# A decoder layer on one core: slot places of the last token block by one-hot products, additions straight into the output, another order of the first stage

## Chip, cores and metric

One core of one Trainium2 chip. The metric is the device time of one execution in microseconds (us), the median of several executions. Lower is better.

## What is computed

The input is x, 2048 tokens of 256 numbers, and a context of 1601 rows. Three residual steps follow one another:

```python
x = x + attn(layernorm(x))            # gated linear attention, 16 heads, chunks
x = x + xattn(layernorm(x), ctx, ctx) # softmax attention over the 1601 context rows
x = x + ffn(layernorm(x))             # 16 experts, each token goes to its best 4
```

The last step is, for one token: logits to 16 experts, the best four, a softmax over these four, and the weighted sum of four experts' outputs:

```python
topv, topi = jax.lax.top_k(logits, 4)
w = softmax(topv)
hidden = gelu(x @ w1[e].T + b1[e])
out = sum over the four e of w[e] * (hidden @ w2[e].T + b2[e])
```

## The kernel before, in words

Everything is float32, but for the parts of keys and queries. Each engine has one hand-written program, its order is the order of the calls, and engines wait for each other on semaphores. The kernel has three stages.

**First stage (lines 153 to 803), linear attention in four blocks of 512 tokens (`NB` = 4).** SP issues all loads in one row (lines 238 to 248). Ahead of the loop over the blocks PE does, for block 0, the layer norm's mean and variance (`mean(0)`, `variance(0)`, lines 603 to 615) and the attention keys (`keys(0, 0)` and `keys(0, 1)`), and for the cross attention the projected context keys of four quarters of 416 context rows (`context_keys(i)`, line 719) and their lengths (`key_lengths(i)`, line 728). ACT turns every quarter into keys and squares (line 389), DVE takes the largest length (`longest_key`, line 543). PE's loop begins with `queries(0, 0)` (line 763) and waits ahead of it for all four largest lengths (`pe.wait_ge(k_lmax, NB)`, line 754). In parallel the exponentials of block 0's keys (`exp_keys`, ACT line 340) are copied by 32 small DMAs from SP (`doubled_keys`, line 225), multiplied on POOL by the rotation table (`rotated_keys`, line 269), and PE's `scores(0, 0)` (line 660) waits for all four of them. POOL then spreads the values (line 281) and splits the context keys into three bfloat16 parts (`key_parts`, line 284).

**Second stage (lines 1307 to 1846), cross attention.** 4 blocks times 52 steps of products on PE (lines 1734, 1745) and exponentials on ACT (line 1446). Beside the steps of block i the routing of block i-1 is done: logits, best four, weights and, for each of its 4 x 128 tokens and 4 choices, a slot (`residual_rows`, `best`, `choice`, `entries` on DVE, lines 1522 to 1609). Slots are grouped by expert; a slot's number is 128 * column + row, column 0 to 255. POOL writes the pair (token number, weight) of each choice into its slot in DRAM, `slot_rows`, with one indirect DMA per 128 tokens and choice: 16 for each block (lines 1374 to 1377). The routing of the last block has nothing beside it. After its 16 scatters have landed SP reads the whole table into the tile `slots` (line 1347). The residual rows of each block are stored in a DRAM tensor `y_rows` (line 1365), its normalised rows in `xn_rows`.

From the counts DVE computes which expert and which column each of 79 tiles of 128 slots has (lines 1653 to 1686); PE turns these into rows on its way (`tile_rows`, line 1873). SP then loads the weights of the first two tiles' experts where these are not expert 0 (lines 1339 to 1345, loads with a condition), and only behind them in its order the table of slots (lines 1346, 1347).

**Third stage, 79 tiles (`TILES`).** POOL gathers the tile's tokens (`gather`, line 1382); PE turns them, multiplies with w1 (line 1861) and w2 (line 1869), ACT does the gelu (line 1474), DVE adds the bias and multiplies by the weight (lines 1697, 1699), and POOL adds the 128 rows to `y_rows` by an indirect DMA that accumulates (`add`, line 1391); an addition waits until the one before has landed. Slots that nobody took hold a token number of 2048 and above, whose rows in `y_rows` are spare. Ahead of the first tile PE does four products without use (`idle_products(4)`, line 1880). At the end SP copies `y_rows` to the output (lines 1354 to 1356).

The lines below are the ones that say how the last additions and the copy hang together:

```python
sp.wait_ge(s_add, 16 * TILES)
sp.dma_start(d["out"].rearrange("o n c -> (o n) c"), y_rows[0:N]).then_inc(out_done, 16)
sp.wait_ge(out_done, 16)
```

## Time and profile before

| | |
|---|---|
| median of 3 runs | 1306.72 us (1305.41 to 1309.56) |
| the profiled execution, its own time | 1309.25 us |
| its span, first to last instruction | 1307.5 us |
| mean granted clock of TensorE | 0.973 |
| PE busy | 1231.3 us, 94% of the span |
| ACT, DVE, POOL busy | 669.5, 418.1, 373.5 us |

A row of the timeline names the engine, the line of the kernel, the operation, what it writes <- what it reads, the shape and how many instructions are merged in it; the bracket holds how long the engine was idle before and who released it. A float32 product stands in the rows as two MATMUL records. PEld is the load of PE's weights. "SPq" is a DMA issue on SP's queue: its duration is the issue, not the transfer. The granted clock is 1.00 at 2.4 GHz and 0.50 at 1.2 GHz.

### The profile page before, as it was taken

The page shows a single profiled execution, that of the slowest core. Times are in us where ns is not written, and L with a number is a line of the kernel's source. Part 1 is how long each engine was busy: PE and PEld are TensorE (multiplying, and loading weights), DVE is VectorE, ACT ScalarE, POOL GpSimd, SP SyncE. Part 2 cuts the span into 40 slices and gives each one's busy share as a digit, 9 for nine tenths or more (in the row PEclk, how much of TensorE's full clock was granted, in tenths as well). Part 3 has the DMA queues.
Part 4 walks back from the last instruction along what each step waited for, and adds up shares of the span by engine and source line. Part 5 has one row for each costly group of instructions (what it writes and reads, how often), then busy time and mean ns, then how long its engine had stood idle before and what let it go on. Part 6 is the DMA issues. An engine that isn't in the chain of part 4 may idle for free.

```text
span 1307.5 us, 29863 instructions
## 1 busy us (share of the span) xinstructions
PE 1231.3 (94%) x10812; PEld 827.8 (63%) x10812; DVE 418.1 (32%) x840; ACT 669.5 (51%) x1218; POOL 373.5 (29%) x402
## 2 busy tenths in 40 slices
PE   6899999999999999999972999999999999999995
PEld 2456556433333333333331999999999999999994
DVE  2688776831133224323531111111111111111110
ACT  3432442599989989989950333333333333333331
POOL 1332330000002221030165334333333333333331
PEclk9899989999999999999985999999999999999998
DMA  6111111840001001000052746557225621526223
GB/s 239 41 34 49 36 48 38 188 107 14 22 19 46 14 22 36 29 14 18 18 210 98 260 131 200 177 154 242 55 32 136 194 40 32 169 64 201 32 36 81
DMA packets 51125, 116.85 MB, mean 89 GB/s; under 512 B 11522, under 2 KB 34642, under 8 KB 43714
## 3 DMA queue, kind: packets, MB, share of 16 engines
q1 hardware_dynamic: 32676, 90.73, 21.3%
q0 software_dynamic: 18368, 24.98, 10.1%
q8 instruction: 58, 0.95, 0.3%
q14 instruction: 23, 0.19, 0.0%
HBM read 203.98 MB, written 23.07 MB: 174 GB/s over the span
## 4 chain that ended last, share of the span: by engine, by line
PE 73%; ACT 2%; issue 2%; DVE 2%; POOL 1%; DMA 1%; POOLq 0%; DVEq 0%; ACTq 0%
PE psum L1861 22%; PE psum L1869 21%; PE psum L1745 14%; PE psum L1734 12%; ACT pr L1446 2%; PE psum L1852 1%; POOL slot_rows L1376 1%; PE psum L1759 1%; PE psum L1095 0%; PE psum L1882 0%; PE psum L1788 0%; PE psum L1779 0%; DMA y_rows<-q_room,idx 0%; PE psum L1059 0%; PE psum L1074 0%
## 5 line engine op out<-in xcount | busy, mean ns | idle before, releaser
L1474 ACT ACTIVATE q_room<-psum,arena 128x128 f32<-128x128 f32 x632 | 180.2, 368 | 423.3 <-PE psum L1861 423.3
L1446 ACT ACTIVATE pr<-psum 128x1024 f32<-128x1024 f32 (+1 forms) x416 | 383.1, 1077 | 24.6 <-PE psum L1734 24.5
L1861 PEld LDWEIGHTS psum<-q_room,arena 128*128 128x128 f32 x2528 | 294.6, 192 | 5.6 <-issue 0.9
L1861 PE MATMUL psum<-q_room,arena 128*128 128x128 f32 x2528 | 295.2, 275 | 1.2 <-DVE q_room L1690 1.2
L1869 PE MATMUL psum<-arena,q_room 128*128 128x256 f32 x1264 | 285.8, 380 | 0.0
L1869 PEld LDWEIGHTS psum<-arena,q_room 128*128 128x128 f32 x1264 | 234.4, 190 | 28.3
L1745 PE MATMUL psum<-pr,v_pad 128*32 128x512 f32 (+1 forms) x1664 | 222.2, 602 | 2.4 <-ACT pr L1446 1.8
L1396 POOL DMA_INDIRECT y_rows<-q_room,idx x79 | 125.5, 1589 | 302.1 <-DVE q_room L1699 258.5
L1734 PE MATMUL psum<-q_room,arena 97*32 97x512 bf16 (+1 forms) x2448 | 165.0, 379 | 0.0
L1734 PEld LDWEIGHTS psum<-q_room,arena 97*32 97x32 bf16 (+1 forms) x2448 | 72.4, 96 | 119.9 <-issue 88.3
L1697 DVE TENSOR_TENSOR yb<-psum,arena 128x256 f32<-128x256 f32 x79 | 33.6, 425 | 251.9 <-PE psum L1869 251.9
L1690 DVE COPY q_room<-psum 128x256 f32<-128x256 f32 x79 | 33.6, 425 | 242.2 <-PE psum L1852 242.2
L1388 POOL DMA_INDIRECT q_room<-xn_rows,idx x79 | 79.8, 1011 | 60.4 <-POOL idx L1384 58.9
L1376 POOL DMA_INDIRECT slot_rows<-entry,slot_i x64 | 62.7, 980 | 107.5 <-DVE slot_i L1609 89.2
L1745 PEld LDWEIGHTS psum<-pr,v_pad 128*32 128x32 f32 (+1 forms) x1664 | 36.1, 108 | 79.5 <-ACT pr L1446 75.1
L1488 DVE COPY arena<-psum 128x512 f32<-128x512 f32 x16 | 11.1, 692 | 199.7 <-PE psum L1745 199.7
L1365 POOL DMA_DIRECT2D y_rows<-ctx_t x4 | 3.5, 866 | 249.6 <-DVE ctx_t L1531 244.8
L1384 POOL COPY idx<-slots 128x1 uint32 x79 | 58.1, 735 | 4.9 <-issue 4.9
L272 POOL TENSOR_TENSOR kf<-ekd,rope 128x512 f32<-128x512 f32 x16 | 21.9, 1368 | 127.0 <-DMA ekd<-ek 127.0
L1734 PE MATMUL psum<-q_room,kk_room 97*32 97x512 bf16 (+1 forms) x816 | 54.6, 379 | 0.9 <-DVE v_pad L1012 0.6
L1734 PEld LDWEIGHTS psum<-q_room,kk_room 97*32 97x32 bf16 (+1 forms) x816 | 23.3, 96 | 43.1 <-issue 30.7
L1495 DVE RECIPROCAL arena<-arena 128x512 f32<-128x512 f32 x15 | 50.3, 3353 | 0.5
(228 smaller groups left out, 976.5 us busy)
## 6 DMA issues: line engine op xcount, KB each, us to landing
arena<-in_f_w_dram SPq DMA_DIRECT2D x81, 1028.0 KB
arena<-in_f_w_dram SPq DMA_DIRECT2D x81, 1024.0 KB
q_room<-q_parts SPq DMA_DIRECT2D x96, 64.0 KB
ekd<-ek SPq DMA_DIRECT2D x128, 32.0 KB, 2.0
arena<-k_parts SPq DMA_DIRECT2D x18, 200.1 KB, 7.1
q_parts<-arena SPq DMA_DIRECT2D x12, 256.0 KB, 4.9
k_parts<-kp SPq DMA_DIRECT2D x12, 208.0 KB, 2.3
y_rows<-ctx_t POOLq DMA_DIRECT2D x4, 512.0 KB, 3.5
```

The costliest lines, as they stand in the source:

```text
L1376: pool.indirect_dma_start(out=slot_rows, out_offset=bass.IndirectOffsetOnAxis(ap=slot_i[:, c, k:k + 1].bitcast(U32), axis=0), in_=entry[:, ...
L1384: pool.tensor_copy(idx[:, a:a + 1], slots[:, bass.ds(at, 1)].bitcast(U32)).then_inc(s_idx, 1)
L1388: pool.indirect_dma_start(out=xg[:, a % 4], out_offset=None, in_=xn_rows, in_offset=bass.IndirectOffsetOnAxis(ap=idx[:, a:a + 1], axis=0)) ...
L1396: pool.indirect_dma_start(out=y_rows, out_offset=bass.IndirectOffsetOnAxis(ap=idx[:, a:a + 1], axis=0), in_=yt[:, a % 2], in_offset=None, ...
L1446: act.activation(pr[0:rows, step % 3, 2 * e:2 * e + 2, :], psum[0:rows, b:b + 2, :], ACT.Exp).then_inc(s_ex, 1)
L1474: act.activation(hid[:, a, f, :], psum[:, 2 * a + b, (f % 4) * P:(f % 4 + 1) * P], ACT.Gelu, bias=w1[:, a, KD * F + f:KD * F + f + 1]).the ...
L1495: dve.reciprocal(rden, rden).then_inc(s_rd, 1)
L1690: dve.tensor_copy(xgt[:, a], psum[:, 6 + a, 0:D].rearrange("p (k t) -> p k t", k=KD)).then_inc(s_xgt, 1)
L1734: mm = pe.matmul(psum[r:r + part, 2 * (p % 3) + j, :], key_rows(h)[0:SHIFT + 1, kt * P + r:kt * P + r + part], q_op[0:SHIFT + 1, h, :], st ...
L1745: mm = pe.matmul(psum[32 * j:32 * j + 32, 6, :], v_pad[0:rows, kt, 4 * g + j, :], pr[0:rows, (GR * i + n) % 3, j, :], start=kt == 0, stop= ...
L1861: mm = pe.matmul(psum[:, 2 * a + b, (f % 4) * P:(f % 4 + 1) * P], w1[:, a, k * F + f * P:k * F + (f + 1) * P], xgt[:, a, k, :], start=k == ...
L1869: mm = pe.matmul(psum[:, 4 + a, 0:D], hid[:, a, f, :], w2[:, a, f, :], start=f == 0, stop=f == FF - 1)
```

## The change

It has three parts.

**First stage.** The loads come in another order and in other pieces (context weights, first quarter of the context, first plane of the constants, block 0 of x, the context's bias, the rest). PE begins with five products on a tile of ones, then `context_keys(0)`, and `context_keys` and `key_lengths` are spread between `mean`, `variance` and `keys` otherwise than before.

PE's first instructions, ahead of its loop. Lines 615/608, 621/614, 626/619 are `mean`, `variance`, `keys`; 732/724 `context_keys`, 741/733 `key_lengths`, 631/624 the loop's first `queries`. Before:

```order
L608 MATMUL psum<-x_t,const 128x512 x2
L614 MATMUL psum<-sq,const 128x512 x2
L724 MATMUL psum<-ctx_t,x_wk 128x416 x4
L619 MATMUL psum<-xa,a_wk 128x512 x2
L733 MATMUL psum<-xn,const 32x416 x2
L724 MATMUL psum<-ctx_t,x_wk 128x416 x4
L619 MATMUL psum<-xa,a_wk 128x512 x2
L733 MATMUL psum<-xn,const 32x416 x2
L724 MATMUL psum<-ctx_t,x_wk 128x416 x4
L733 MATMUL psum<-xn,const 32x416 x2
L724 MATMUL psum<-ctx_t,x_wk 128x416 x4
L733 MATMUL psum<-xn,const 32x416 x2
```

Now:

```order
L746 MATMUL psum<-ones 128x512 x5
L732 MATMUL psum<-ctx_t,x_wk 128x416 x4
L615 MATMUL psum<-x_t,const 128x512 x2
L741 MATMUL psum<-xn,const 32x416 x2
L732 MATMUL psum<-ctx_t,x_wk 128x416 x4
L621 MATMUL psum<-sq,const 128x512 x2
L741 MATMUL psum<-xn,const 32x416 x2
L732 MATMUL psum<-ctx_t,x_wk 128x416 x4
L626 MATMUL psum<-xa,a_wk 128x512 x4
L741 MATMUL psum<-xn,const 32x416 x2
L732 MATMUL psum<-ctx_t,x_wk 128x416 x4
L741 MATMUL psum<-xn,const 32x416 x2
```

The products are the same but for the five at the front; the first quarter's keys now stand ahead of the mean, and both `keys` stand together behind the third quarter.

SP's loads at the start, now (before: constants whole, block 0 of x, `a_wk`, the context whole, `x_wk`, `x_bk`):

```order
L243 DMA x_wk<-in_x_wk_dram 128x512
L241 DMA ctx_t<-in_ctx_t_dram 128x2x416
L245 DMA const<-in_const_dram 128x128
L246 DMA x_t<-in_x_t_dram 128x2x512
L247 DMA x_bk<-in_x_bk_dram 128x2
L241 DMA ctx_t<-in_ctx_t_dram 128x2x1248
L249 DMA const<-in_const_dram 128x640
L250 DMA a_wk<-in_a_wk_dram 128x512
```

PE waits ahead of `context_keys(0)` for `x_wk` and `x_bk`, the first and the fifth of these loads, and for the first quarter of the context.

**Places of the last block.** Only the first of its four token tiles (`SENT` = 1) is scattered, 4 indirect DMAs instead of 16. For the 12 other pairs of token tile and choice (`PAIRS` = 12) DVE makes two one-hot rows per token (its slot's row, 128 wide, and column, 256 wide), ACT scales the first by the token number (less that of an unused slot) and by the weight, and PE multiplies and sums over the tokens in two PSUM banks. DVE adds the sum to the table `slots` that SP has read. Four places in a ring are used, so that pair n waits for the product of pair n-4. Token numbers in the table are now float32 numbers rather than integers.

PE between the routing of the last block (`counts`) and the first gathered tile. Before:

```order
L1797 MATMUL psum<-chosen,const 128x64
L1877 MATMUL psum<-const,tile_of 1x79 x2
L1882 MATMUL psum<-ones 128x512 x4
L1852 MATMUL psum<-const,q_room 128x128 x2
L1861 MATMUL psum<-q_room,arena 128x128 x16
```

Now:

```order
L1862 MATMUL psum<-chosen,const 128x64
L1958 MATMUL psum<-x_t 128x256 x10
L1942 MATMUL psum<-const,tile_of 1x79 x2
L1958 MATMUL psum<-x_t 128x256 x14
L1947 MATMUL psum<-ones 128x512 x4
L1917 MATMUL psum<-const,q_room 128x128 x2
L1926 MATMUL psum<-q_room,arena 128x128 x16
```

`tile_rows` (line 1942, before 1877), on which the weight loads of the first tiles rest, now stands behind the products of five pairs. On DVE four pairs' one-hots stand ahead of the computation of the tiles, four between it and the reading of `tile_rows`' result, and four behind.

**Additions.** `y_rows` is the output itself; unused slots' rows are left out of the additions by a bound (`bounds_check=N - 1`), and the copy at the end is gone.

The core of the diff:

```diff
@@ sync, first stage
-                sp.dma_start(const[:, :, :], d["const"]).then_inc(ld_const, 16)
+                def context(i, own):
+                    sp.dma_start(ctx_t[:, :, own], d["ctx_t"][:, :, own]).then_inc(ld_cq[i], 16)
+                sp.dma_start(x_wk[:], d["x_wk"]).then_inc(ld_ctx, 16)
+                context(0, slice(0, KPART))
+                sp.dma_start(const[:, 0:1, :], d["const"][:, 0:1, :]).then_inc(ld_x0, 16)
                 sp.dma_start(x_t[:, :, 0:BLK], d["x_t"][:, :, 0:BLK]).then_inc(ld_x0, 16)
+                sp.dma_start(x_bk[:], d["x_bk"]).then_inc(ld_ctx, 16)
+                context(1, slice(KPART, KEYP))
+                sp.dma_start(const[:, 1:6, :], d["const"][:, 1:6, :]).then_inc(ld_const, 16)
                 sp.dma_start(a_wk[:], d["a_wk"]).then_inc(ld_wk, 16)
-                for dst, name in ((ctx_t, "ctx_t"), (x_wk, "x_wk"), (x_bk, "x_bk")):
-                    sp.dma_start(dst[:], d[name]).then_inc(ld_ctx, 16)
...
@@ tensor, first stage
+                pe.wait_ge(set_up, 1)
+                for _ in range(5):
+                    pe.matmul(psum[:, 7, :], ones[:, 0:P], ones[:], start=True, stop=True)
+                pe.wait_ge(ld_ctx, 16 * 2)
+                context_keys(0)
+                pe.wait_ge(ld_x0, 16 * 2)
+                mean(0)
                 pe.wait_ge(ld_const, 16)
-                pe.wait_ge(ld_x0, 16)
-                mean(0)
+                key_lengths(0)
+                context_keys(1)
                 variance(0)
...
@@ sync, routing and end
-                sp.wait_ge(s_scat, 16 * TT * TOPK)
+                sp.wait_ge(s_scat, 16 * ((NB - 1) * NC + SENT) * TOPK)
                 sp.dma_start(slots[:], slot_rows.rearrange("(p t) c -> p (t c)", p=P)).then_inc(l_slots, 16)
...
                 sp.wait_ge(s_add, 16 * TILES)
-                sp.dma_start(d["out"].rearrange("o n c -> (o n) c"), y_rows[0:N]).then_inc(out_done, 16)
-                sp.wait_ge(out_done, 16)
@@ gpsimd
-                    for c in range(NC):
+                    for c in range(NC if j < NB - 1 else SENT):
...
                     at = pool.value_load(place[0:1, bass.ds(t, 1)], min_val=0, max_val=2 * SPAN - 2)
-                    pool.tensor_copy(idx[:, a:a + 1], slots[:, bass.ds(at, 1)].bitcast(U32)).then_inc(s_idx, 1)
+                    pool.wait_ge(s_slots, 1)
+                    pool.tensor_copy(idx[:, a:a + 1], slots[:, bass.ds(at, 1)]).then_inc(s_idx, 1)
...
-                                            in_=yt[:, a % 2], in_offset=None, compute_op=ALU.add).then_inc(s_add, 16)
+                                            in_=yt[:, a % 2], in_offset=None, bounds_check=N - 1, oob_is_err=False, compute_op=ALU.add).then_inc(s_add, 16)
@@ scalar
+                for n in range(PAIRS):
...
+                    act.activation(at[:, P:2 * P], at[:, 0:P], ACT.Copy, scale=token[:, SENT + c, k:k + 1]).then_inc(s_scaled, 1)
+                    act.activation(at[:, 2 * P:3 * P], at[:, 0:P], ACT.Copy, scale=entry[:, SENT + c, k, 1:2]).then_inc(s_scaled, 1)
@@ vector
+                def one_hot(n):
...
+                    if n >= RING:
+                        dve.wait_ge(s_prod, n - RING + 1)
+                    dve.tensor_scalar(at[:, 0:P], counting[:, 0:P], row[:, SENT + c, k:k + 1], None, ALU.is_equal).then_inc(s_hot, 1)
+                    dve.tensor_scalar(at[:, 3 * P:HOT], counting, col[:, SENT + c, k:k + 1], None, ALU.is_equal).then_inc(s_hot, 1)
...
+                dve.wait_ge(l_slots, 16)
+                dve.wait_ge(s_prod, PAIRS)
+                merged = slots[:, 0:2 * EXP * TT].rearrange("p (t c) -> p c t", c=2)
+                dve.tensor_tensor(merged, merged, psum[:, 6:8, 0:EXP * TT], ALU.add).then_inc(s_slots, 1)
@@ tensor, ahead of the tiles
-                tile_rows()
                 pe.wait_ge(s_within, 5 * NB)
-                pe.wait_ge(l_slots, 16)
+                for n in range(PAIRS):
+                    if n == 5:
+                        tile_rows()
...
+                pe.wait_ge(s_slots, 1)
                 idle_products(4)
```

## Rows read from the trace of the kernel before

**Rows 1.** Profile page, costliest groups: form xcount | busy, mean ns of one | idle before.
```profile
L1869 PE MATMUL psum<-arena,q_room 128*128 128x256 f32 x1264 | 285.8, 380 | 0.0
...
L1396 POOL DMA_INDIRECT y_rows<-q_room,idx x79 | 125.5, 1589 | 302.1 <-DVE q_room L1699 258.5
```

**Rows 2.** Timeline, first 58 us: start us, duration us, engine, line, op [idle before].
```profile
6.93 3.70 PE L608 MATMUL psum<-x_t,const 128*128 128x512 f32 x4 [6.93 <-DMA x_t<-in_x_t_dram]
...
22.67 0.69 ACT L340 ACTIVATE ek<-psum,ngm 128x512 f32<-128x512 f32 x1 [1.85 <-DVE ngm L460]
...
27.68 3.06 PE L724 MATMUL psum<-ctx_t,x_wk 128*128 128x416 f32 x8
...
37.01 0.89 PE L733 MATMUL psum<-xn,const 128*32 128x416 f32 x4 [1.20 <-ACT xn L396]
...
37.95 0.58 DVE L545 TENSOR_REDUCE k_len<-psum 64x1 f32<-64x416 f32 x1 [4.50 <-PE psum L733]
...
38.63 3.67 PE L624 MATMUL psum<-xa,a_wq 128*128 128x512 f32 x8 [0.73 <-issue]
...
42.14 1.88 PE L608 MATMUL psum<-x_t,const 128*128 128x512 f32 x4
...
45.53 1.27 POOL L272 TENSOR_TENSOR kf<-ekd,rope 128x512 f32<-128x512 f32 x1 [3.37 <-DMA ekd<-ek]
...
57.38 0.50 PE L674 MATMUL psum<-qc,kf 32*128 32x128 f32 x6
```

**Rows 3.** DMA issues of the first 60 us: KB, median us from issue to landing.
```profile
x_t<-in_x_t_dram SPq DMA_DIRECT2D x1, 512.0 KB, 5.6
...
a_wk<-in_a_wk_dram SPq DMA_DIRECT2D x1, 256.0 KB, 5.5
...
x_bk<-in_x_bk_dram SPq DMA_DIRECT2D x1, 1.0 KB, 8.7
```

**Rows 4.** Durations min/median/max of line 450 (ns), the normalisation on DVE.
```profile
L450 DVE TENSOR_TENSOR xa<-cent,rstd x5: 1211/1226/2782, 17.8 to 189.9; 128x1024 f32<-128x1024 f32 x5
```

**Rows 5.** Timeline between the last attention block and the experts: POOL, DVE, PE, ACT.
```profile
687.23 0.17 DVE L1609 CAST slot_i<-slot_t 128x16 int32<-128x16 f32 x1
...
687.70 1.06 POOL L1376 DMA_INDIRECT slot_rows<-entry,slot_i  x1 [1.10 <-DVE slot_i L1609]
...
689.42 0.21 DVE L1678 TENSOR_SCALAR tile_of<-tile_of,rconst 128x1 f32<-128x1 f32 x1
...
690.92 0.22 DVE L1685 TENSOR_SCALAR place<-psum 1x79 int32<-1x79 f32 x1
...
711.63 6.34 PE L1882 MATMUL psum<-ones 128*128 128x512 f32 x8 [21.16 <-DMA slots<-slot_rows]
...
720.86 1.14 ACT L1474 ACTIVATE q_room<-psum,arena 128x128 f32<-128x128 f32 x4 [38.03 <-PE psum L1861]
```

**Rows 6.** Chain of waits, same stretch: start us, duration us, what.
```profile
706.76 2.10 DMA slot_rows<-entry,slot_i
...
708.88 2.61 DMA slots<-slot_rows
```

**Rows 7.** Timeline of SP's DMA issues, same stretch.
```profile
695.30 0.34 SPq L1320 DMA_DIRECT2D arena<-in_f_w_dram  x1
...
708.88 0.33 SPq L1347 DMA_DIRECT2D slots<-slot_rows  x1
```

**Rows 8.** Busy time by stretch (PE, PEld, DVE, ACT, POOL), granted clock, DMA share, GB/s.
```profile
701.00:702.00 1.00, 0.00 (x0) 0.00 (x0) 0.00 (x0) 0.00 (x0) 0.69 (x2) 0.50 0.43 151
...
716.00:718.00 2.00, 2.00 (x6) 0.88 (x4) 0.00 (x0) 0.00 (x0) 1.24 (x3) 0.75 0.24 66
```

**Rows 9.** Durations min/median/max of line 1699 (ns), DVE in the experts' stage.
```profile
L1699 DVE TENSOR_SCALAR q_room<-yb,slots x79: 352/353/356, 731.7 to 1292.8; 128x256 f32<-128x256 f32 x79
```

**Rows 10.** End of the program: chain of waits, then timeline of SP.
```profile
1290.44 3.71 DMA y_rows<-q_room,idx
...
1298.73 0.62 SPq L1355 DMA_DIRECT2D out_dram<-y_rows  x1
```

More of the change, by code:

```diff
@@ L68, in routing_constants @@
     table[:, NC * EXP + EXP:NC * EXP + EXP + TILES] = np.arange(TILES)[None]
-    table[:, NC * EXP + EXP + TILES:] = np.arange(TT + 1)[None] * P + np.arange(P)[:, None]
+    first = NC * EXP + EXP + TILES
+    table[:, first:first + TT + 1] = np.arange(TT + 1)[None] * P + np.arange(P)[:, None]
+    table[:, first + TT + 1:] = np.arange(EXP * TT)[None]
     return table
@@ L197, in decoder_layer @@
             minus = sba("minus", [P, BLK // 2], BF16)
-            s_wos = sema("wos")
+            s_wos = sema("wos"); ld_cq = [sema("ld_cq_%d" % i) for i in range(2)]
             s_mean = sema("mean"); s_cent = sema("cent"); s_sq = sema("sq"); s_var = sema("var")
@@ L1237, in decoder_layer, with hot_at, pair @@
             entry = sbb("entry", [P, NC, TOPK, 2])
+            col = sbb("col", [P, NC, TOPK])
+            row = sbb("row", [P, NC, TOPK])
+            token = sbb("token", [P, NC, TOPK])
+            SENT = 1
+            PAIRS = (NC - SENT) * TOPK
+            RING = 4
+            HOT = 3 * P + EXP * TT
+            def hot_at(n):
+                k, w = divmod(n % RING, 2)
+                return x_t[:, k, w * HOT:(w + 1) * HOT]
+            def pair(n):
+                return n // TOPK, n % TOPK
             need_i = sbb("need_i", [P, EXP], I32)
@@ L1280, in decoder_layer @@
             s_yb = seme("yb"); s_y = seme("y"); s_add = seme("add")
+            s_col = seme("col"); s_hot = seme("hot"); s_scaled = seme("scaled"); s_prod = seme("prod"); s_slots = seme("whole")
             G = 4
@@ L1651, in _ @@
                 entries(NB - 1)
+                dve.wait_ge(s_col, 2)
+                dve.scalar_tensor_tensor(out=token[:], in0=tok_no[:, (NB - 1) * NC:NB * NC].unsqueeze(2).to_broadcast([P, NC, TOPK]), scalar=float(-N),
+                                         in1=row[:], op0=ALU.add, op1=ALU.subtract).then_inc(s_col, 1)
+                def one_hot(n):
+                    c, k = pair(n)
+                    at = hot_at(n)
+                    if n >= RING:
+                        dve.wait_ge(s_prod, n - RING + 1)
+                    dve.tensor_scalar(at[:, 0:P], counting[:, 0:P], row[:, SENT + c, k:k + 1], None, ALU.is_equal).then_inc(s_hot, 1)
+                    dve.tensor_scalar(at[:, 3 * P:HOT], counting, col[:, SENT + c, k:k + 1], None, ALU.is_equal).then_inc(s_hot, 1)
+                dve.wait_ge(s_col, 3)
+                for n in range(RING):
+                    one_hot(n)
                 dve.wait_ge(s_within, 5 * NB)
@@ L1678, in _ @@
                 dve.tensor_scalar(tile_of[:, 1:2], tile_of[:, 1:2], tok_no[:, 0:1], float(EXP * TT), ALU.add, ALU.min).then_inc(s_etile, 1)
+                for n in range(RING, 2 * RING):
+                    one_hot(n)
                 experts, places = psum[0:1, 3, 0:TILES], psum[0:1, 3, P:P + TILES]
@@ L1686, in _ @@
                 dve.wait_ge(s_etile, 17)
+                for n in range(2 * RING, PAIRS):
+                    one_hot(n)
+                dve.wait_ge(l_slots, 16)
+                dve.wait_ge(s_prod, PAIRS)
+                merged = slots[:, 0:2 * EXP * TT].rearrange("p (t c) -> p c t", c=2)
+                dve.tensor_tensor(merged, merged, psum[:, 6:8, 0:EXP * TT], ALU.add).then_inc(s_slots, 1)
+                dve.wait_ge(s_slots, 1)
                 def turn(t, a):
@@ L1882, in idle_products @@
                         pe.matmul(psum[:, 2, :], ones[:, 0:P], ones[:], start=True, stop=True)
-                tile_rows()
                 pe.wait_ge(s_within, 5 * NB)
-                pe.wait_ge(l_slots, 16)
+                pe.wait_ge(s_os, 4 * NB)
+                for n in range(PAIRS):
+                    if n == 5:
+                        tile_rows()
+                    at = hot_at(n)
+                    pe.wait_ge(s_hot, 2 * n + 2)
+                    for w in range(2):
+                        pe.wait_ge(s_scaled, 2 * n + w + 1)
+                        mm = pe.matmul(psum[:, 6 + w, 0:EXP * TT], at[:, (1 + w) * P:(2 + w) * P], at[:, 3 * P:HOT],
+                                       start=n == 0, stop=n == PAIRS - 1)
+                    mm.then_inc(s_prod, 1)
+                pe.wait_ge(s_slots, 1)
                 idle_products(4)
```

94 lines of the change are left out of this document (50 added, 44 removed).

## The prediction

> **What bounds the kernel now.** I read the page's costliest groups first. PE multiplies in the experts' stage without idle time, 0.0 us ahead of the products with w2 [rows 1], and 79 tiles at PE's pace fill the program from about 719 us to 1289 us. In the two attention stages PE is the engine that the others wait for as well. The change touches none of these products. It touches three stretches in which PE stands still or works on preparation: ahead of PE's loop at 38.63 us [rows 2], between the last block's slots (687.23 us) and the first product of the experts' stage at 711.63 us [rows 5], and behind the last addition [rows 10]. In the timelines the reader is to see that nothing runs beside these stretches, so what they lose the program loses, as long as all that follows is released by the same chain.
>
> **First stage.** Before, PE starts at 6.93 us, at the lower clock: the first mean takes 3.70 us, the same shape later 1.88 us [rows 2]. The loop at 38.63 us waits for the fourth of the longest keys, DVE's 0.58 us from 37.95 us. Between them PE idled for ACT and DVE at several places. The new order removes these waits, because a context quarter fills each, and raises the clock in time by five products.
>
> When does PE begin its real work now? The bias `x_bk` is needed and lies behind 1248 KB in SP's row of loads; before, 896 KB had to land until 6.93 us. A transfer of 1 KB took 8.7 us because it stood behind others, as long as 512 KB of x and 256 KB of `a_wk` took less, 5.6 and 5.5 us [rows 3]. Between 6.9 us (as before) and 9.7 us (6.93 times 1248/896) I take 8.6 us, for the five products end there too: they cost 1.85 us each at the lower clock (half of 3.70) and 0.94 us at the upper; after the idle products of 711.63 us the granted clock averages 0.75 in the stretch from 716 to 718 us, so it rose at 717.0, 5.4 us after they began [rows 5, 8]. Begun at 1.5 us, that is 5.4 us at the lower level and two products more.
>
> From 8.6 us PE has four quarters at 3.06 us, mean, variance and two keys at 1.88 us each, and four lengths at 0.89 us [rows 2]: 12.2 + 7.5 + 3.6 = 23.3 us. At the end two passes of ACT (about 1.2 us, from 0.69 us for a larger shape) and DVE's 0.58 us stand open. The loop then begins at 33.7 us instead of 38.63: 4.9 us earlier.
>
> Is something else late next? The exponentials of block 0's keys came at 22.67 us. Now they stand behind three quarters, two lengths, mean, variance and one key product: 8.6 + 9.2 + 1.8 + 3.8 + 1.9 = 25.3 us, plus 1.3 us of DVE's maximum as before: 26.6 us, which is 3.9 us later. The 32 copies that SP issues behind them and POOL's last rotation move from 45.53 to 49.4 us and end at 50.7 us. The scores that need them stood at 57.38 us and would now be at 52.5 us [rows 2]. So 1.8 us of slack are left, and the 4.9 us hold. But POOL's splitting of the context keys now meets DVE's normalisation of block 1, of which one instance among five took 2.782 us instead of 1.21 us [rows 4]. Between 0 and 1.6 us I take 0.4 us, since this result has about that much slack to PE's next key product. First stage: 4.5 us.
>
> The Trainium skill ("SBUF — State Buffer", section "SBUF: two separate sides") says that an operation of VectorE with two inputs in SBUF and one of GpSimd that reads SBUF exclude each other for the whole instruction. By that rule the whole 1.6 us would be lost here, and the sum would be 1.2 us smaller.
>
> **Last block's places.** Removed: 12 of 16 scatters, 1.27 us apart (706.76 less 687.70, by 15) [rows 5, 6], 15.2 us. The four that stay begin at about 687.8 us and have landed by 693.7 us (3 x 1.27 + 2.10 us). But SP reads the table behind the weight loads of the first two tiles, and these wait for the tile numbers. Those were ready at 691.14 us; the last load was issued by 695.64 us, 4.5 us later [rows 5, 7].
>
> When are the numbers ready now? DVE's first one-hots are through at about 688.3 us. PE needs 1.85 us per pair (two products of 256 columns) at the lower clock and 0.90 us at the upper (285.8 us by 632 products) [rows 1, 2]. DVE needs at most 2 x 0.353 us per pair [rows 9], ACT 2 x 0.285 us (1.14 us for four) [rows 5], so PE sets the pace. If the clock rises 5.4 us after the start, five pairs take 5.4 us plus 2.1 pairs at 0.90 us, to 695.6 us. `tile_rows` and DVE's reading of it took 1.5 us (689.63 to 691.14); at the upper clock I take 1.3 us. The numbers are ready at 696.9 us, 5.8 us later than before.
>
> The last weight load thus goes out at 701.4 us. Before, the transfer ended at about 701.4 us, for the stretch from 701 to 702 us has a DMA share of 0.43 [rows 8]; now at 707.2 us. The table stands behind it in SP's row. As `x_bk` shows [rows 3], a small transfer waits for its predecessors, so it lands at about 707.8 us rather than 2.61 us after its issue [rows 6]. The remaining seven pairs end at 702.2 us and are covered by this. DVE's addition of 512 columns costs some 0.7 us, and the idle products start at 708.6 instead of 711.63 us: 3.0 us won. They still take 6.34 us, because PE has stood for 6 us. Without the queue in front the table would land at 704.0 us and 6.8 us be won; if the numbers come 3 us later, nothing.
>
> The Trainium skill ("DMA: Bandwidth & Descriptors", section "Queues, rings and completion order") says that each DMA engine consumes a ring's descriptors in order. By that rule the win is the 3.0 us, by the read's own row, with nothing ahead of it, 6.8 us.
>
> **Additions and end.** The copy from 1298.73 us to the end of the span at 1307.5 us goes: 8.8 us [rows 10]. Nothing replaces it. Unused slots now move nothing, and at the end two additions follow each other, each waiting for the landing of the last (3.71 us) [rows 10]. Between 0 and 2.6 us I take 1.3 us for it. In the tile loop additions are covered, for POOL idles 302.1 us ahead of 79 of them, 3.8 us each [rows 1]. End: 10.1 us.
>
> **Sum.** 4.5 + 3.0 + 10.1 = 17.6 us. The profiled execution (1309.25 us) would take 1291.6 us. It stood 2.5 us above the median of 1306.72 us, so the median becomes **1289 us**.
>
> **Rivals.**
> - A: the table does not wait behind the weights. For it speaks its own 2.61 us, against it the 8.7 us of `x_bk`. 3.8 us more: 1285 us.
> - B: the first stage is held by its loads: PE begins at 9.7 us and DVE loses the whole 1.6 us to POOL. 1.1 + 1.2 us less: 1291 us. For it speaks the proportion of the bytes, against it that the transfers sped up with time.
> - C: the one-hots are slower than their rows, or the clock rises late, and the numbers are ready 3 us later still: nothing is won in the middle, 1292 us.
> - D, slower: the bound on the additions makes each one longer on POOL. An addition is issued in 1.59 us and has 3.8 us of idle time ahead [rows 1]. From 5.4 us on POOL sets the pace of the tiles, and from 5.6 us (17.6/79 = 0.22 us more) the kernel is slower. At 6.0 us it costs 0.6 x 79 = 47 us, 1336 us. Against it: the instruction list shows no instruction more, and threefold time for a comparison is a lot.
>
> **Chances.** The forecast has 0.56, A 0.15, B 0.14, C 0.09, D 0.03; 0.03 remain for a gain lost elsewhere. The forecast's own range is 1286 to 1292 us. With A to C and their mixtures the range goes from 1281 (A with 4 us more at the two ends) to 1295 us (B and C together). What a measurement of this kernel can tell from no change is about 0.3%, 3.9 us. All cases but D and the rest are faster by more: faster 0.94, within 0.3% 0.03, slower 0.03.
>
> **What would show it.** The loop's first queries at 33 to 35 us; the last rotation of block 0 before the scores; `place` ready near 697 us and the idle products near 708.6 us with the table landing right behind the weights; tiles at the same pace; no copy, and the last addition within 4 us of the end. Wrong would be: idle time of PE between tiles, additions longer than 1.6 us, or a start of the idle products before 706 us or after 711 us.

## The result and the profile after

| | before | changed |
|---|---|---|
| median | 1307.09 us (1305.41 to 1309.56, 4 runs) | 1286.20 us (1285.62 to 1286.98, 4 runs) |
| profiled execution | 1309.25 us | 1285.62 us |
| its span | 1307.5 us | 1283.8 us |
| mean granted clock | 0.973 | 0.988 |

The ratio is 0.9839, with a 95% interval from 0.9822 to 0.9856: faster by 20.9 us. The forecast was 1289 us with a range of 1281 to 1295 us. In a second job the changed kernel took 1287.25 us beside 1305.76 us, ratio 0.9857 [0.9840, 0.9873], 18.5 us.

The experts' stage is what it was. The page's costliest groups, answering to [rows 1]:

```profile
L1934 PE MATMUL psum<-arena,q_room 128*128 128x256 f32 x1264 | 285.7, 379 | 0.0
...
L1424 POOL DMA_INDIRECT out_dram<-q_room,idx x79 | 125.2, 1585 | 302.1 <-DVE q_room L1764 266.7
```

Before, these read 380 ns, 1589 ns and 302.1 us. So the whole difference lies in the stretches that the prediction named, and in one that it left out. The timeline of the first stage of the changed kernel, answering to [rows 2] (columns as there):

```profile
1.49 6.24 PE L746 MATMUL psum<-ones 128*128 128x512 f32 x10 [1.49 <-DVE zz L559]
...
8.42 3.06 PE L732 MATMUL psum<-ctx_t,x_wk 128*128 128x416 f32 x8 [0.70 <-DMA x_bk<-in_x_bk_dram]
...
25.46 0.69 ACT L348 ACTIVATE ek<-psum,ngm 128x512 f32<-128x512 f32 x1 [1.78 <-DVE ngm L468]
...
32.68 3.67 PE L631 MATMUL psum<-xa,a_wq 128*128 128x512 f32 x8 [0.81 <-issue]
...
48.66 1.26 POOL L280 TENSOR_TENSOR kf<-ekd,rope 128x512 f32<-128x512 f32 x1 [3.79 <-DMA ekd<-ek]
...
50.19 0.39 PE L681 MATMUL psum<-qc,kf 32*128 32x128 f32 x3
```

The loop on PE begins at 32.68 instead of 38.63 us: 5.95 us. The exponentials of block 0's keys come later (25.46 instead of 22.67 us), and so does the last rotation, which ends at 49.92 us, 0.3 us ahead of the scores that need it. Nothing is lost by it.

But the 5.95 us have become 11.49 us by the last block's slots (DVE's `slot_i` at 675.74 instead of 687.23 us). The stage between holds the same instructions. What differs is seen in the timelines of PE at the queries (L624, now L631) and at the output products (L657, now L664) of the blocks. Before:

```profile
80.95 3.70 PE L624 MATMUL psum<-xa,a_wq 128*128 128x512 f32 x8
...
99.02 5.40 PE L657 MATMUL psum<-og,a_wos 128*128 128x512 f32 x8
...
125.63 3.70 PE L624 MATMUL psum<-xa,a_wq 128*128 128x512 f32 x8
```

After:

```profile
72.72 3.70 PE L631 MATMUL psum<-xa,a_wq 128*128 128x512 f32 x8
...
90.79 3.70 PE L664 MATMUL psum<-og,a_wos 128*128 128x512 f32 x8
...
115.70 3.70 PE L631 MATMUL psum<-xa,a_wq 128*128 128x512 f32 x8
```

The output products take 3.70 us where the clock holds and 5.40 us where it falls in their midst, and from these queries to the next block's are 42.98 instead of 44.68 us. By block the differences are 2.28 us (first, from 38.63 to 80.95 us before, from 32.68 to 72.72 us now), 1.70 us (second), nothing (third, where both fall once) and 1.65 us (fourth, to 220.48 us before and 208.95 us now). At the output products above the granted clock was 0.80 from 98 to 100 us and 0.50 from 100 to 102 us before, and is 1.00 from 90 to 94 us now. In block 0, PE's granted clock from 52 to 56 us was 0.65 before, behind 4 us in which PE was busy for 1.71 us; now it is 1.00. The experiments ask below whether this is the change's doing.

The middle, timeline of PE, DVE and SP's issues, and the chain of waits (the line of the table read), answering to [rows 5 to 7]:

```profile
675.74 0.17 DVE L1649 CAST slot_i<-slot_t 128x16 int32<-128x16 f32 x1
...
676.90 6.44 PE L1958 MATMUL psum<-x_t 128*128 128x256 f32 x20 [4.62 <-DVE x_t L1702]
...
684.16 0.22 DVE L1742 TENSOR_SCALAR place<-psum 1x79 int32<-1x79 f32 x1
...
688.52 0.34 SPq L1349 DMA_DIRECT2D arena<-in_f_w_dram  x1
...
688.91 0.43 SPq L1376 DMA_DIRECT2D slots<-slot_rows  x1
...
688.91 6.93 DMA slots<-slot_rows
...
695.87 0.69 DVE L1750 TENSOR_TENSOR slots<-slots,psum 128x512 f32<-128x512 f32 x1 [8.78 <-DMA slots<-slot_rows]
...
696.61 5.97 PE L1947 MATMUL psum<-ones 128*128 128x512 f32 x8 [6.66 <-DVE slots L1750]
```

From `slot_i` to the idle products are 20.87 us; before, they were 24.40 us (711.63 less 687.23) [rows 5]. The products of one-hots are through at 689.95 us (the last 28 records take 6.31 us from 683.64 us), so PE, DVE and POOL all stood until 695.87 us for one read of 257 KB that took 6.9 us instead of 2.61 us [rows 6]. In the row by stretch, all 16 DMA engines are at work meanwhile (DMA share 1.03, 436 GB/s):

```profile
690.00:692.00 2.00, 0.00 (x0) 0.00 (x0) 0.00 (x0) 0.00 (x0) 0.00 (x0) 1.00 1.03 436
```

The end: a line of the chain of waits, the timeline, and then SP's waits (line waited for: us in total, times, longest us), answering to [rows 10]. Now:

```profile
1275.15 2.71 DMA out_dram<-q_room,idx
```

```profile
1277.42 0.35 DVE L1764 TENSOR_SCALAR q_room<-yb,slots 128x256 f32<-128x256 f32 x1 [0.16 <-DVE yb L1762]
1278.72 1.55 POOL L1424 DMA_INDIRECT out_dram<-q_room,idx  x1 [2.02 <-DMA out_dram<-q_room,idx]
```

```profile
SPq L854 <- DMA out_dram<-q_room,idx: 14.9, 1, 14.9
SPq L854 <- PEq L854: 2.1, 1, 2.1
```

Before, timeline and SP's wait:

```profile
1292.81 0.35 DVE L1699 TENSOR_SCALAR q_room<-yb,slots 128x256 f32<-128x256 f32 x1 [0.16 <-DVE yb L1697]
```

```profile
SPq L842 <- PEq L842: 0.2, 1, 0.2
```

From DVE's last scaled rows to the end of the span are 6.4 us (1283.8 less 1277.42). Before they were 14.7 us (1307.5 less 1292.81): 8.3 us. The last addition but one took 2.71 us to land instead of 3.71 us, and moved 0.00 MB, like the last. With the copy gone, 2.1 us stand open in which the profile has SP wait for PE's sequencer at the close of the program; before, with the copy in front, that was 0.2 us.

So the two spans differ by 5.95 (first stage) + 5.54 (the blocks that follow) + 3.5 (middle) + 8.3 (end) = 23.3 us of 23.7 us; the last 0.4 us are the idle products, 5.97 instead of 6.34 us.

### The profile page after: what moved, and what is told of

Its sections match the earlier page's. It is cut to its first block, busy times and chain, and to the rows that moved or that the text cites. A ratio compares the mean times of both kernels' runs of the same rounds, so it can differ in the third digit from the quotient of the medians.

```text
span 1283.8 us, 30123 instructions
## 1 busy us (share of the span) xinstructions
PE 1239.3 (97%) x10870; PEld 836.0 (65%) x10870; DVE 424.2 (33%) x868; ACT 677.8 (53%) x1242; POOL 362.6 (28%) x390
## 4 chain that ended last, share of the span: by engine, by line
PE 75%; DVE 2%; ACT 2%; issue 2%; DMA 1%; SPq 0%; POOLq 0%; DVEq 0%; ACTq 0%
PE psum L1926 22%; PE psum L1934 21%; PE psum L1810 14%; PE psum L1799 12%; ACT pr L1473 2%; PE psum L1917 1%; PE psum L1824 1%; DMA slots<-slot_rows 1%; PE psum L1107 1%; PE psum L1958 1%; PE psum L1947 0%; PE psum L1853 0%; PE psum L1844 0%; PE psum L1071 0%; PE psum L1086 0%
## 5 line engine op out<-in xcount | busy, mean ns | idle before, releaser
L1424 POOL DMA_INDIRECT out_dram<-q_room,idx x79 | 125.2, 1585 | 302.1 <-DVE q_room L1764 266.7
L1403 POOL DMA_INDIRECT slot_rows<-entry,slot_i x52 | 51.3, 987 | 103.8 <-DVE slot_i L1649 89.2
L1392 POOL DMA_DIRECT2D out_dram<-ctx_t x4 | 3.5, 865 | 249.6 <-DVE ctx_t L1566 244.8
L1412 POOL CAST idx<-slots 128x1 uint32 x79 | 58.5, 741 | 15.7 <-DVE slots L1750 15.6
```

What stands on the lines that cost most here:

```text
L1403: pool.indirect_dma_start(out=slot_rows, out_offset=bass.IndirectOffsetOnAxis(ap=slot_i[:, c, k:k + 1].bitcast(U32), axis=0), in_=entry[:, ...
L1412: pool.tensor_copy(idx[:, a:a + 1], slots[:, bass.ds(at, 1)]).then_inc(s_idx, 1)
L1424: pool.indirect_dma_start(out=y_rows, out_offset=bass.IndirectOffsetOnAxis(ap=idx[:, a:a + 1], axis=0), in_=yt[:, a % 2], in_offset=None, ...
```

## The experiments

All times are beside runs of the kernel before in the same job: 1305.58 us for e1 to e4, 1305.76 us for e5 to e8, 1304.30 us for e9 to e12.

**e1, e2, e3: each part alone, on the kernel before.** e1 has the first stage's hunks of the diff, e2 those of the one-hots, e3 the following:

```diff
-        y_rows = nc.dram_tensor("y_rows", (N + P, D), F32, kind="Internal").ap()
+        y_rows = d["out"].rearrange("o n c -> (o n) c")
-                sp.dma_start(d["out"].rearrange("o n c -> (o n) c"), y_rows[0:N]).then_inc(out_done, 16)
-                                            in_=yt[:, a % 2], in_offset=None, compute_op=ALU.add).then_inc(s_add, 16)
+                                            in_=yt[:, a % 2], in_offset=None, bounds_check=N - 1, oob_is_err=False, compute_op=ALU.add).then_inc(s_add, 16)
```

> The kernel before with the first stage's part of the change alone (order of loads, five products on ones, context keys spread). The trace of the changed kernel has its last slots 11.5 us earlier than before (675.74 against 687.23 us), of which 5.9 us are there when PE's loop begins. Theory 1: all 11.5 us come from this part, 5.9 us from the order and 5.6 us because PE's products between blocks run at the upper clock more of the time; then this kernel is about 11 us faster than before in its profile, and 8 to 11 us in the median. Theory 2: the order gives 5.9 us and the clock's 5.6 us are the chance of one profiled execution of before; then the median is 5 to 7 us faster.

> The kernel before with the one-hot products alone. Theory 1: 3 to 3.6 us faster, because the table's read waits in SP's queue behind the second tile's weights (696.61 - 675.74 = 20.9 us from the last slots to the idle products, before 24.4 us). Rival: the parts are not independent and it gives the 6.8 us of a read that is not held; then 6 to 7 us.

> The kernel before with the additions straight into the output alone, with their bound. From the last scaled rows to the end of the span it was 14.7 us before and is 6.4 us in the changed kernel. Theory 1: 8.3 us faster, made of the copy's time less the end of the program that remains, and the shorter landing of additions that move nothing. Rival: the loop of tiles changes its pace by the bound, then it differs from 8.3 us by a multiple of 79 times that difference.

| | median | ratio | less than before |
|---|---|---|---|
| e1, first stage | 1299.90 us | 0.9954 [0.9943, 0.9966] | 5.7 us |
| e2, one-hots | 1301.72 us | 0.9965 [0.9952, 0.9978] | 3.9 us |
| e3, additions | 1296.83 us | 0.9932 [0.9919, 0.9945] | 8.75 us |

The parts add up to 18.3 us beside 18.5 and 20.9 us for the whole. Each ratio is good to some 1.7 us, so if the parts help or hinder each other, it is by less than that noise shows. e1 came out by its theory 2, e3 by its theory 1. e2 came out by its theory 1: its interval, 2.9 to 6.3 us, just reaches its rival's 6 us, but its trace has the held read and not the rival's. e1 and e3 come out by their traces as the changed kernel did: loop at 32.67 us; 6.4 us from the last scaled rows to the end. e2 shows the same wait in front of the addition, and 20.80 us from `slot_i` to the idle products:

```profile
704.51 0.69 DVE L1742 TENSOR_TENSOR slots<-slots,psum 128x512 f32<-128x512 f32 x1 [8.96 <-DMA slots<-slot_rows]
705.25 5.75 PE L1939 MATMUL psum<-ones 128*128 128x512 f32 x8 [6.84 <-DVE slots L1742]
```

e1's profiled execution shows a gain of the same size as the changed kernel's up to `slot_i` (675.70 us). Its own time was 1297.35 us, though, 2.55 us below its median, and the profile of before stood 2.2 us above the median beside it (1309.25 against 1307.09 us). The median of e1 gained 5.7 us, and its loop alone began 5.96 us earlier. So the 5.5 us of clock in the two profiles are not what the medians show. The executions themselves point at the clock: of e1's six, the two at 1297.1 and 1297.4 us have a mean granted clock of 0.979, the four at 1299.5 to 1301.2 us 0.976.

**e4: the changed kernel without the five products.**

```diff
-                for _ in range(5):
-                    pe.matmul(psum[:, 7, :], ones[:, 0:P], ones[:], start=True, stop=True)
```

> The changed kernel without the five products on ones at the start. Theory 1: PE's first products run at the lower clock for some 4 to 5 us, so the loop starts 2 to 3 us later, and nothing else changes: 2 to 3 us slower than the changed kernel. Theory 2: the five products also set where TensorE's clock is up in the later blocks; then the products between blocks fall back to the lower level and it is 5 to 8 us slower. Theory 3: PE's preparation is covered by ACT and DVE: no difference.

Measured: 1291.14 us, ratio 0.9891 [0.9877, 0.9906]. That is 14.4 us below before, where the changed kernel stands 18.5 us below (e5, another job): the products are worth about 4 us, between theory 1 and theory 2, and the two intervals leave from 2 to 7 us. Two of them are seen in the timeline of the first stage, where the first quarter takes 5.17 instead of 3.06 us and the loop begins at 34.66 us (in the six profiles with the products and the whole change it began between 32.61 and 33.52 us):

```profile
8.28 5.17 PE L732 MATMUL psum<-ctx_t,x_wk 128*128 128x416 f32 x8 [8.28 <-DMA x_bk<-in_x_bk_dram]
...
34.66 3.67 PE L631 MATMUL psum<-xa,a_wq 128*128 128x512 f32 x8 [0.81 <-issue]
```

Where the other two lie is not shown. In this profile the granted clock from 48 to 52 us is 0.73 where the changed kernel has 1.00, and the loop's start to `slot_i` takes 645.50 us instead of 643.06 us; but single profiles of one and the same kernel differ there by as much (the table at the end of the experiments).

**e5: the changed kernel again.**

> The changed kernel again, as the reference for the runs of this job. Both theories: 1286 us (1285.6 to 1287.0 so far). In its profile the table read issued at 688.9 us landed about 6.9 us later, PE idled until 696.6 us.

Measured: 1287.25 us, 0.9857 [0.9840, 0.9873]. The addition waited until 696.48 us, the table having been issued at 689.37 us.

**e6: the table read issued ahead of the weights.** In the changed kernel, SP's two lines move up:

```diff
+                sp.wait_ge(s_scat, 16 * ((NB - 1) * NC + SENT) * TOPK)
+                sp.dma_start(slots[:], slot_rows.rearrange("(p t) c -> p (t c)", p=P)).then_inc(l_slots, 16)
                 sp.wait_ge(s_etile, 17)
                 for a in range(2):
                     e, new = expert(a), renewed(a)
...
-                sp.wait_ge(s_scat, 16 * ((NB - 1) * NC + SENT) * TOPK)
-                sp.dma_start(slots[:], slot_rows.rearrange("(p t) c -> p (t c)", p=P)).then_inc(l_slots, 16)
```

> The changed kernel with one line moved: SP reads the slot table before it waits for the tile numbers and issues the weight loads of the first two tiles. Theory 1 (the table lands late because it stands behind the weights in SP's row): it is issued at about 682.5 us, lands 2.6 to 3 us later, by 686 us. DVE's addition then waits for the products alone, which end at 689.95 us, so it runs at about 690 us instead of 695.9 us, the idle products begin at 690.8 us instead of 696.6 us, and with the clock still up they take 3.8 us instead of 6.0 us. The weights are issued 0.4 to 0.8 us later and land by about 696.3 us, when the first product with w1 would begin at 697 to 698 us instead of 703.4 us. Time 5 to 6 us shorter, 1280.5 us. Theory 2 (a read of slot_rows is slow while the weights move, wherever it stands, or the products are what DVE waits for): the addition stays at about 695.9 us, the time within 1 us of the changed kernel.

Measured: 1282.20 us (1280.00 to 1282.58), 0.9815 [0.9800, 0.9830]; 5.05 us less than e5 in the same job. DMA issues in the middle stretch (KB each, median us from issue to landing), of the changed kernel:

```profile
slots<-slot_rows SPq DMA_DIRECT2D x1, 257.0 KB, 6.9
```

and of e6, followed by its timeline:

```profile
slots<-slot_rows SPq DMA_DIRECT2D x1, 257.0 KB, 2.6
```

```profile
681.49 0.33 SPq L1369 DMA_DIRECT2D slots<-slot_rows  x1
...
689.41 0.69 DVE L1750 TENSOR_TENSOR slots<-slots,psum 128x512 f32<-128x512 f32 x1 [2.97 <-PE psum L1958]
690.15 3.70 PE L1947 MATMUL psum<-ones 128*128 128x512 f32 x8 [0.85 <-DVE slots L1750]
695.15 0.44 PE L1917 MATMUL psum<-const,q_room 128*128 128x128 f32 x2 [1.30 <-DMA q_room<-xn_rows,idx]
...
696.18 5.47 PE L1926 MATMUL psum<-q_room,arena 128*128 128x128 f32 x32 [0.59 <-DVE q_room L1755]
```

The same read takes 2.6 us, and DVE's addition now waits for the products alone. Moving the issue thus gave back 4.3 us of landing and 5 us of time, as theory 1 has it. Theory 2 is not quite answered by this run though, since here the read was over (684.1 us) before the weights moved (DMA share 0.00 from 684 to 688 us), so it could still be slow wherever weights move beside it. The packets recorded in the traces settle that. In the changed kernel the weights that moved were 2 MB, the loads of the second tile (128 packets of 8224 bytes and 128 of 8192, from 688.87 to 694.86 us); the first tile's loads have a condition that was not met. The read, issued at 688.91 us, has its 128 packets of 2056 bytes from 694.39 to 695.52 us, when the weights' were nearly through. In e6 the first gather, 128 KB on POOL's queue, was issued at 691.27 us while the weights moved. Its packets began at 693.80 us, ahead of the weights' end (694.43 us), and it landed after 3.83 us instead of 2.7 to 2.9 us in the changed kernel, where no weights moved. So the company of the weights cost a transfer on another queue about 1 us, and the place in SP's row cost the read its 4.3 us.

From `slot_i` to the idle products are 15.16 us now, 5.7 us less, and these take 2.3 us less (3.70 instead of 5.97 us). Of these 8.0 us PE gives back 1.5 us ahead of the first products with w1, since it has to wait for the first gathered rows (in the changed kernel the idle products covered that wait), and 1.6 us more because the first 32 products with w1 took 5.47 instead of 3.84 us at a lower clock (granted 0.50 from 698 to 700 us). That was not expected. PE had stood for 1.30 us ahead of the gathered rows; whether this is the cause is looked at in e10 to e12.

**e7: the bound alone.** The kernel before with `bounds_check=N - 1, oob_is_err=False` in the additions.

> The kernel before with nothing changed but the bound on the rows of the additions, so that slots without a token add nothing; the copy of the output stays. Theory 1: additions take POOL the same 1.55 to 1.64 us, POOL idles some 300 us ahead of them, tiles keep 7.14 us; at the end the last additions move 0.00 MB and land in 2.7 us instead of 3.7 us, once or twice: 0 to 2 us shorter. Theory 2 (rival D of the prediction: the bound costs POOL time): additions of 2 us and more each; only above 5.4 us would the tiles be held.

Measured: 1303.77 us, 0.9977 [0.9965, 0.9990], 2.0 us less by the medians (1.3 to 4.6 us by the interval). The page's row of the additions:

```profile
L1396 POOL DMA_INDIRECT y_rows<-q_room,idx x79 | 125.5, 1589 | 300.3 <-DVE q_room L1699 258.2
```

The duration is that of [rows 1] to the nanosecond, so rival D is out. The chain at the end has 2.68 us where [rows 10] has 3.71 us:

```profile
1288.93 2.68 DMA y_rows<-q_room,idx
```

**e8 and e9: the five products alone, on the kernel before.** (The ones are set first, and the waits on the set-up are adjusted.)

> The kernel before with the five products ahead of PE's first mean and nothing else (the ones are set first, and the waits on the set-up adjusted; the order of the first stage stays). Theory 1 (the products buy the upper clock, the order buys the idle time): the first mean begins at 7.8 us instead of 6.93 us and takes 1.88 us instead of 3.70 us, PE's loop begins 0.5 to 2 us before 38.6 us, the time is 0 to 2.5 us shorter; products and order together, 6 us at the loop, are then more than the sum of this and of the order alone (the changed kernel without the products began its loop at 34.66 us, 4 us early). Theory 2 (the products alone do it): loop near 34 us and 4 us or more won. Theory 3: the products only delay the mean, the time is the same or up to 1 us longer.

Measured: 1309.40 us, 1.0026 [1.0013, 1.0038], 3.6 us more. I had put the products behind PE's waits for const and x; they ran from 6.96 us and pushed the mean to 13.58 us. The run tells what a delay does, not what the products do. What it shows by the way: the loop began 4.9 us late (43.55 us), but the three blocks behind it held the clock twice (output products 3.70, 3.70 and 5.40 us), and `slot_i` was at 685.64 us, 1.6 us ahead of the profile of before. That execution stood 2.1 us below its median, and the profile of before 2.2 us above its own, so the 1.6 us are within what two profiles differ by.

> The kernel before with the five products ahead of PE's waits for const and x, where the changed kernel has them too (in e8_warm_only they stood behind these waits, began at 6.96 us and pushed the first mean to 13.58 us and the loop to 43.55 us, so that run did not test what it was meant to). Theory 1 (the products buy the clock, the order buys the idle time): the products run from 1.5 to about 7.3 us, the mean follows at once and takes 1.88 us, the clock then falls while PE waits for centring and squares, and the loop begins 1 to 2.5 us before 38.6 us; time 1 to 2.5 us shorter than before. Theory 2 (the products alone bring the 4 to 5 us that the changed kernel loses without them): 4 us or more. Theory 3: nothing, within 1 us.

Measured: 1304.54 us beside 1304.30 us, 1.0000 [0.9991, 1.0009]: theory 3. Timeline of PE:

```profile
1.49 7.42 PE L738 MATMUL psum<-ones 128*128 128x512 f32 x10 [1.49 <-DVE zz L551]
...
8.74 1.88 PE L608 MATMUL psum<-x_t,const 128*128 128x512 f32 x4
...
13.20 2.92 PE L614 MATMUL psum<-sq,const 128*128 128x512 f32 x4 [2.57 <-ACT sq L312]
...
38.63 3.67 PE L624 MATMUL psum<-xa,a_wq 128*128 128x512 f32 x8 [0.73 <-issue]
```

The mean is faster by 1.82 us but begins 1.81 us later, and the loop begins at 38.63 us, as before [rows 2]. In the old order the products buy nothing; in the new one about 4 us. A reason is at hand, but no run isolates it: in the new order PE's first data are there at 8.42 us and the products end at 7.73 us, so they delay nothing, and real products then follow without a gap until 29.8 us; in the old order they pushed the mean back, and behind it PE stood for centring and squares until 13.20 us.

**e10, e11, e12: four, five and two idle products behind the early table read.**

```diff
-                idle_products(4)
+                idle_products(5)
```

> The kernel of e6_table_first again, as the reference of this job for the next two: 1281 to 1283 us. Idle products from 690.2 us, 3.70 us; first products with w1 at 696.2 us at the lower clock (5.47 us instead of 3.84 us), since PE stood from 693.85 to 695.15 us and the granted clock fell to 0.50 from 698 to 700 us.

> e6_table_first with five idle products instead of four. Theory 1 (the clock fell because PE stood for 1.3 us between the idle products and the first gathered rows): the fifth ends at about 694.8 us, just ahead of the rows at 695.15 us, the clock stays up, the first 32 products with w1 take 3.84 us instead of 5.47 us; 1.0 to 1.6 us shorter than e10. Theory 2 (the fall comes from PE's low activity in the whole stretch, the 2.5 us ahead of the idle products or the waits for DVE's copies included): w1 takes 5 us or more, the time is within 0.7 us of e10.

> e6_table_first with two idle products instead of four. Since the clock is up when they begin, they only hold it: PE now stands from 692.0 to 695.15 us. If holding the clock is worth anything, the first products with w1 (32 at 5.47 us in e6) and then the second 32 run at the lower clock too, 0.5 to 2 us longer than e10. If the four did not hold it anyway, the time is within 0.5 us of e10.

| idle products | median | ratio | first 32 with w1 in the profile |
|---|---|---|---|
| 4 (e6) | 1282.20 us | 0.9815 [0.9800, 0.9830] | 5.47 us |
| 4 (e10) | 1283.04 us | 0.9837 [0.9820, 0.9853] | 3.84 us |
| 5 (e11) | 1279.76 us | 0.9817 [0.9803, 0.9830] | 3.84 us |
| 2 (e12) | 1280.87 us | 0.9827 [0.9814, 0.9841] | 5.47 us |

Inconclusive. With five, the clock held (w1 3.84 us, as expected), with two it fell, and with four it did the one thing in one execution and the other in the next. Ahead of the first gathered rows PE had stood for 0.35 us (five) and 1.10 us (e10), where the clock held, and for 1.30 us (e6) and 2.79 us (two), where it fell. That fits theory 1 of e11, but four executions don't prove it. But the medians don't follow the number, and the ratios overlap; e10's runs spread from 1279.81 to 1285.51 us. 1.6 us can't be told here. What stands is that all four with the early read lie below the changed kernel, by median (1279.8 to 1283.0 us against 1286.2 and 1287.3 us) and by ratio (0.9815 to 0.9837 against 0.9839 and 0.9857), and e6 does so clearly in one job with it. The early read makes the fastest kernels of this study; between four and five idle products nothing is decided.

**The clock in the blocks, over all profiles.** From the loop's start to `slot_i` PE's work is the same in every kernel here. The time of it, and how far each profiled execution stood from the median of its kernel:

| profile | loop | `slot_i` | between | own time less median |
|---|---|---|---|---|
| before (to 1307.09) | 38.63 | 687.23 | 648.60 | +2.2 |
| e2 | 38.90 | 684.45 | 645.55 | +0.7 |
| e3 | 38.78 | 682.60 | 643.82 | -1.4 |
| e7 | 39.52 | 686.48 | 646.96 | +2.1 |
| e8 | 43.55 | 685.64 | 642.09 | -2.1 |
| e9 | 38.63 | 685.80 | 647.17 | +2.4 |
| e1 | 32.67 | 675.70 | 643.03 | -2.5 |
| changed | 32.68 | 675.74 | 643.06 | -0.6 |
| e4 (no products) | 34.66 | 680.16 | 645.50 | -1.2 |
| e5 | 33.24 | 676.01 | 642.77 | -1.0 |
| e6 | 32.91 | 674.99 | 642.08 | -2.2 |
| e10 | 32.61 | 676.37 | 643.76 | -3.2 |
| e11 | 33.52 | 675.57 | 642.05 | -0.8 |
| e12 | 32.79 | 676.54 | 643.75 | 0.0 |

Taking the last column off the one before it gives, for the six with the old order, 644.2 to 646.4 us, 645.1 us on average, and for the seven with the new one and the five products 642.8 to 647.0 us, 644.4 us on average; e4 has 646.7 us. This is an estimate, for it puts all of an execution's deviation into this stretch. By it much of the spread between executions is clock in the blocks, and the new order has less than 1 us of it, not 5.5 us. That is less than the seven differ among themselves, so it can't be told from nothing.

## Why the prediction was right

The time and the sign were right; the sum of 17.6 us stands against 18.3 us for the parts, and 18.5 and 20.9 us in two jobs. It is so near partly by luck: the first two terms were too small by 1.2 and 0.9 us, the last too large by 1.35 us. 1286.20 us lies at the lower edge of the forecast's own 1286 to 1292 us.

- **First stage, 4.5 us forecast, 5.7 us measured (e1).** The start was right in number (8.42 us against 8.6 us), and partly by luck. The 8.6 us were chosen because the five products were to end there; they ended at 7.73 us, and PE stood 0.70 us more for the bias, which landed 5.2 us after its issue at 3.19 us. The loop began 1.0 us earlier than the 33.7 us of the sum, since the work between took 24.3 us, not 25.1 us, and it began 0.2 us sooner. The exponentials came at 25.46 us against 26.6 us and the last rotation ended at 49.92 us against 50.7 us. But the slack was 0.3 us and not 1.8 us, since the scores came at 50.19 us and not at 52.5 us. The 0.4 us taken off for DVE and POOL meeting did not come: block 1's normalisation took 1.24 us. The long instance (2.779 us) is still among the five, as in [rows 4], in a later block. The prediction took the rule of the Trainium skill ("SBUF — State Buffer", "SBUF: two separate sides") as a loss of DVE's. The rule has the engine that comes second wait, and so it was (timeline rows of the changed kernel):

```profile
50.03 1.24 DVE L458 TENSOR_TENSOR xa<-cent,rstd 128x1024 f32<-128x1024 f32 x1 [1.56 <-ACT rstd L328]
50.18 1.25 POOL L289 TENSOR_SCALAR v_hd<-v_pl 128x128 f32<-128x128 f32 x1
...
133.47 2.09 POOL L303 TENSOR_TENSOR kp<-kk_room,kp 128x832 bf16<-128x832 f32 x1
133.86 2.78 DVE L458 TENSOR_TENSOR xa<-cent,rstd 128x1024 f32<-128x1024 f32 x1
```

At 50 us DVE came first and kept its 1.24 us, and POOL's small operation took 1.25 us, where its neighbours take 0.29 us, and ended 0.16 us behind DVE's. POOL lost 0.96 us, for which PE did not wait (it first used POOL's result at 55.60 us, without having stood). At 133 us POOL came first, and DVE's 2.78 us are the 1.70 us to POOL's end and 1.08 us of its own.

- **Middle, 3.0 us forecast, 3.9 us (e2), 3.5 us in the profile to the idle products.** This was the step with the most in it, and its mechanism held: the tile numbers came 4.7 us later than before (8.42 us behind `slot_i` against 3.69 us) where 5.8 us were forecast, the last load went out and the table behind it, and the addition waited for that. The table landed 6.9 us after its issue; the forecast had 6.4 us (701.4 to 707.8 us). The size was off by the tile numbers, since PE's pairs were at the upper clock after about 3.8 us (granted clock 0.82 from 680 to 682 us), not after 5.4 us (0.82 is the mean of 0.72 us at 0.50 and 1.28 us at 1.00). Rival C is out. Rival A (not queued) is refuted by the 6.9 us themselves, and by the packets of the read, which ran from 694.39 us on, 5.5 us after its issue; read first (e6), the same table lands in 2.6 us. The rule of the Trainium skill ("DMA: Bandwidth & Descriptors", "Queues, rings and completion order"), that each engine consumes a ring's descriptors in order, agrees: 6.9 us behind the weights, 2.6 us ahead of them.
- **End, 10.1 us forecast, 8.3 us in the profile, 8.75 us measured (e3).** This is the term that was too large. "The copy from 1298.73 us to the end of the span goes: 8.8 us. Nothing replaces it" is not so: SP now waits 2.1 us for PE's sequencer to close, where it waited 0.2 us behind the copy. 6.4 us of the 8.8 us went (8.8 less the 2.4 us between the last landing and the end). The shorter landings gave 1.9 us (5.9 us to the copy's issue against 4.0 us to the last landing), within the 0 to 2.6 us of the bounds, and e7 has the same 2.0 us by itself.
- **Rival B** is out: PE began at 8.42 us, not 9.7 us. **Rival D** is out by e7.
- **What was left out:** the clock of the blocks behind the first stage. Since by the estimate above the kernels hardly differ in it, that cost the forecast next to nothing, but each of the two profiles shows it as if it were a gain.

## What to carry to other kernels

The order in which one queue issues its DMAs is an order of arrival: a small read for which three engines wait, issued behind 2 MB of weights that are needed later, arrives with them. Issue it when its own condition is met, even if that stands ahead of another wait. A part that you take off the end of a program is worth only what it takes until the next thing closes, so read what is hidden beneath it. And before you name a cause for a difference of a few us between two profiles, see how far each stands from the median of its kernel: two of them here differed by 5.5 us in a stretch where, as far as the medians let one estimate, the kernels differ by less than one. When two engines meet at the same memory, look at the durations of both: the loss can stand at the one that nobody was watching.

## What was not expected

- Products put in front to raise the clock were worth 0 in one order (e9, 1.0000 [0.9991, 1.0009]) and about 4 us in the other (e4). They took 7.42 us in e9 and 6.24 us in the changed kernel, though both began at 1.49 us: the products' records shorten, as they do at the upper clock, after six of ten in e9 and after three of ten in the changed kernel (the granted clock's row reads 1.00 throughout these first 8 us and does not show it).
- An addition of 128 rows that are all out of bounds moves 0.00 MB (changed kernel, the last two), yet still takes 1.55 us of POOL and 2.7 us to land; one of rows in bounds took 3.7 us (e7, [rows 10]).
- Delaying the first mean by 6.65 us (e8) cost 3.6 us in the median, less than the delay. The loop began 4.9 us late, and the rest is not accounted for: what its single profile shows behind the loop is within the spread of profiles.
